# Cross attention: the last key rows as value vectors, joined to the value products once a group

## The chip, the core and the metric

One Trainium2 chip, one of its cores. The metric is the device time of one launch in microseconds (us). The kernel before takes 1339.12 us, the median of three runs (1337.34 to 1340.36).

## The reference

The kernel computes one perceiver block on 32 sequences of 32 tokens with 512 features: cross attention to a context, then self attention, then a mixture of experts. Only the cross attention is touched by the change:

```python
q = (x @ W_q).reshape(b, n, HEADS, DIM_HEAD)          # 8 heads of 64
k = (context @ W_k).reshape(b, j, HEADS, DIM_HEAD)    # context: 32 x 257 x 384
v = (context @ W_v).reshape(b, j, HEADS, DIM_HEAD)
sim = jnp.einsum('bihd,bjhd->bhij', q, k) * scale
sim = jnp.where(mask[:, None, None, :], sim, max_neg)
attn = jax.nn.softmax(sim, axis=-1)
out = jnp.einsum('bhij,bjhd->bihd', attn, v).reshape(b, n, INNER)
return out @ W_o + b_o                                # added to x
```

There are 257 keys: 2 x 128 and one more, the last row.

## The kernel before

**Precision and split.** Matrix products run on fp32r operands. Each fp32 operand is split into a high part, rounded by ScalarE as it copies, and a low part, the difference, taken by VectorE (or by GpSimd where both inputs are in SBUF). `products` (lines 40 to 45) then issues three matmuls: low by high, high by low, high by high. The names end in h and l: `ch`, `cl` the context of an item, `cTh`, `cTl` its transpose, `qkh`, `qkl` the queries multiplied by W_k, `pth`, `ptl` the transposed probabilities, `oh`, `ol` the output before W_v, `aoh`, `aol` the output before W_o.

**Order of the sums.** Keys and values are never formed. The queries are multiplied by W_k first (`absorb`, line 303), scores are taken against the transposed context (`scores`, 319), the probabilities weigh the context rows (`attend`, 347), and W_v comes last, per group (`values`, 363), then W_o (`project`, 377).

**Groups and items.** The 1024 tokens are 8 groups of 128, that is 4 sequences (items) each. An item has two row blocks s of 128 rows (even and odd heads by 32 tokens). Group 0 is written out, groups 1 to 6 are a hardware loop, group 7 is written out, since it also prepares the next stage. Before group 0 lies the head: layernorm of x, the transposes, all queries, the split weights, and the scores of items 0 and 1.

**The last row.** `attend` contracts over 256 keys with 6 matmuls for each third c of the features (two key blocks, three products), 18 an item, and adds the 257th key by one more matmul for each c (line 360): the stationary side is `last4`, four rows for high, low, high, low of the last context row, in a tile padded with zeros to 128 rows; the moving side is `p4`, the last probability of each row in four forms. `last4` comes through DRAM: in the head ScalarE and VectorE split the last rows of all items (lines 601 and 833), SP writes them to `last_dram` and reads them back, four rows an item (`load_last`, line 203). `p4` comes from `turn_probs` (line 335): two small transposes of the last column (line 344) beside four full ones (343), a copy on ScalarE (494) and a scaled sum on VectorE (706), behind the split of the other probabilities (493 and 704). `attend` waits for `p4_ready` and `last4_in`.

**What sets the order.** Each engine has its queue written out by hand, and engines wait for one another by semaphores. In a group TensorE runs: turn_probs(0), project of the group before, attend(0), turn_probs(1), scores(3), absorb(next, 0), attend(1), turn_probs(2), absorb(next, 1 and 2), attend(2), turn_probs(3), scores(next, 0), attend(3), scores(next, 1), values, scores(next, 2). VectorE, at the end of a group (lines 775 to 800): split_probs(3), masked_max(4) (the mask, line 639, two maxima, 646, and their negation, 650), x plus the bias of W_o (784), normalise(4) (a reciprocal, 656, and two scalings, 660), split_out(3) (711), masked_max(5), normalise(5), the split of the output before W_o (800). ScalarE there: split_probs, a context split (482), the exponentials (488), a split of the transposed context (478), split_out(3) (498). GpSimd takes the low parts of the context, transposed (863) and plain (867). SP issues every load. Item numbers 4 to 7 in a group are items 0 to 3 of the next.

**Weights.** W_o is loaded first and split in the head (`split_weights(2, ...)`, 618 and 845), W_v later and split in group 0 (555 and, on GpSimd, 878). `raw` tiles of both share memory with other tiles.

Of the kernel before, what the change touches and what calls it, by code (L numbers as in the profile page):

```python
# [105 lines left out]
def cross_attention(nc, ps, x_dram, ctxT, ctx, mask, wq, wkT, wv, wo, bo, ident_dram, rows_dram, last_dram, wq_next, wk_next, rel_bias, onehot_dram, nxt, x, ident, stats, free):  # L106
# [7 lines left out]
    woh, wol = sb("woh", [P, XP, D], F32R), sb("wol", [P, XP, D], F32R)  # L114
    aoh, aol = sb("aoh", [P, XP, P], F32R), sb("aol", [P, XP, P], F32R)
# [3 lines left out]
    last4 = sb("last4", [P, 2, CD], F32R)  # L119
    mask_all = sb("mask_all", [P, B * J], U8, 1)  # L120
    mask_bias = sb("mask_bias", [P, J], F32)
    p4_hi, p4 = sb("p4_hi", [4, 2 * P], F32R), sb("p4", [P, 2 * P], F32R)
    xb, bo_sb = sb("xb", [P, D], F32), sb("bo_sb", [P, D], F32)
    rows, stand = sb("rows", [4, 2], F32), sb("stand", [P, 1], F32)
# [9 lines left out]
    wo_raw = nc.alloc_sbuf_tensor_at("wo_raw", [P, XP, D], F32, offset=late)  # L134
# [5 lines left out]
    lasth, lastl = sb("lasth", [B, CD], F32R), sb("lastl", [B, CD], F32R)  # L140
# [11 lines left out]
    wv_raw = kept("wv_raw", [P, KC, D], F32)  # L152
# [7 lines left out]
    p4_ps = ps[0:4, 7, 0:2 * P]  # L160

    with semaphores(nc, "a_") as sem:
# [3 lines left out]
        wq_hi, wq_lo, wv_lo = sem("wq_hi"), sem("wq_lo"), sem("wv_lo")  # L166
        w_hi, w_lo, zeroed = sem("w_hi"), sem("w_lo"), sem("zeroed")
        last_hi, last_lo = sem("last_hi"), sem("last_lo")
# [3 lines left out]
        last4_in = [sem(f"last4_in{n}") for n in range(2)]  # L172
# [6 lines left out]
        inv_ready, prob_ready, pt_done, pt_hi, pt_lo, p4_hi_ready, p4_ready = (  # L179
            sem(n) for n in ("inv_ready", "prob_ready", "pt_done", "pt_hi", "pt_lo", "p4_hi_ready", "p4_ready"))  # L180
# [7 lines left out]
        with nc.Block() as block:  # L188
            @block.sync
            def _(sp):  # L190
# [12 lines left out]
                def load_last(g, b):  # L203
                    n = g * BPG + b
                    if not (isinstance(g, int) and n < 2):
                        sp.wait_ge(pv_done, sp.snap(n - 1))
                    sp.dma_start(last4[0:4, b % 2, :].bitcast(F32), last_dram[bass.ds(n, 1)].rearrange("a r c -> (a r) c")).then_inc(last4_in[b % 2], 16)
# [13 lines left out]
                sp.dma_start(rows[:, :], rows_dram).then_inc(const_in, 16)  # L221
# [1755 lines left out]
```

## Time and profile before

| | |
|---|---|
| median of 3 runs | 1339.12 us |
| the profiled execution | 1340.47 us, its span 1338.7 us |
| TensorE busy | 1280.7 us (96%), granted clock 0.988 of 2.4 GHz |
| VectorE, ScalarE, GpSimd busy | 1026.4, 752.4, 331.8 us |
| cross attention (with its head) | from 0 to about 346 us |
| self attention and mixture | the rest |

Durations in a profile are those of single instructions. Matmuls overlap, so the pace is read from the distance of starts and not from durations. An idle time in brackets names the last thing that the engine waited for. TensorE is PE, VectorE DVE, ScalarE ACT, GpSimd POOL, SyncE's queue SP.

### The profile page before, as it was taken

The page shows a single profiled execution, that of the slowest core. Times are in us where ns is not written, and L with a number is a line of the kernel's source. Part 1 is how long each engine was busy: PE and PEld are TensorE (multiplying, and loading weights), DVE is VectorE, ACT ScalarE, POOL GpSimd, SP SyncE. Part 2 cuts the span into 40 slices and gives each one's busy share as a digit, 9 for nine tenths or more (in the row PEclk, how much of TensorE's full clock was granted, in tenths as well). Part 3 has the DMA queues.
Part 4 walks back from the last instruction along what each step waited for, and adds up shares of the span by engine and source line. Part 5 has one row for each costly group of instructions (what it writes and reads, how often), then busy time and mean ns, then how long its engine had stood idle before and what let it go on. Part 6 is the DMA issues. An engine that isn't in the chain of part 4 may idle for free.

```text
span 1338.7 us, 21683 instructions
## 1 busy us (share of the span) xinstructions
PE 1280.7 (96%) x7914; PEld 1084.6 (81%) x7914; DVE 1026.4 (77%) x1394; ACT 752.4 (56%) x944; POOL 331.8 (25%) x207
## 2 busy tenths in 40 slices
PE   4999999998799999998999999999999999999996
PEld 3789999998688888785788888888888888888885
DVE  6567777776456566663898499999999999999994
ACT  3566566666244333432223287777777777777772
POOL 0354444441111121111331012222222222212212
PEclk9999999999899999998999999999999999999999
DMA  7233233231021110004411299999999999999971
GB/s 252 89 97 95 85 94 91 84 87 32 26 62 32 31 53 26 26 32 161 179 63 40 110 422 413 399 375 374 368 376 366 368 371 378 374 357 384 372 275 16
DMA packets 77070, 262.10 MB, mean 196 GB/s; under 512 B 6824, under 2 KB 40520, under 8 KB 52328
## 3 DMA queue, kind: packets, MB, share of 16 engines
q1 hardware_dynamic: 73448, 253.19, 51.2%
q0 software_dynamic: 3584, 8.39, 2.7%
q8 instruction: 25, 0.41, 0.1%
q14 instruction: 13, 0.11, 0.0%
HBM read 252.98 MB, written 8.59 MB: 195 GB/s over the span
## 4 chain that ended last, share of the span: by engine, by line
PE 51%; DVE 1%; issue 1%; ACT 0%; POOLq 0%; POOL 0%; DVEq 0%; ACTq 0%
PE ps L43 16%; PE ps L45 16%; PE ps L44 16%; PE ps L1553 2%; PE ps L1538 1%; DVE c_slots_lo L1804 0%; DVE c_best_at L1753 0%; DVE c_best L1755 0%; DVE c_htl L1799 0%; ACT c_wdh L1672 0%; ACT c_weh L1672 0%; POOLq L1416 0%; DVE c_score L1759 0%; DVE c_score L1726 0%; ACT c_hth L1678 0%
## 5 line engine op out<-in xcount | busy, mean ns | idle before, releaser
L1804 DVE TENSOR_TENSOR c_slots_lo<-c_slots,c_weh 128x2048 fp32r<-128x2048 f32 x128 | 287.6, 2287 | 9.3 <-ACT c_weh L1672 9.3
L1672 ACT ACTIVATE c_weh<-c_slots 128x2048 fp32r<-128x2048 f32 x128 | 238.0, 1910 | 2.6 <-PE ps L45 2.1
L43 PE MATMUL ps<-c_weh,c_xgtl 128*128 128x512 f32 x512 | 205.1, 401 | 0.0
L45 PE MATMUL ps<-c_weh,c_xgth 128*128 128x512 f32 x512 | 200.0, 391 | 0.0
L44 PE MATMUL ps<-c_slots_lo,c_xgth 128*128 128x512 f32 x512 | 199.6, 390 | 0.0
L1672 ACT ACTIVATE c_wdh<-c_slots 128x2048 fp32r<-128x2048 f32 x64 | 122.8, 1918 | 136.0 <-PE ps L45 136.0
L1804 DVE TENSOR_TENSOR c_slots_lo<-c_slots,c_wdh 128x2048 fp32r<-128x2048 f32 x64 | 146.2, 2284 | 0.0
L1898 POOL TENSOR_TENSOR c_pool_stand<-ident 128x1 f32<-128x1 f32 x16 | 31.7, 1980 | 351.3 <-DVE c_eo L1814 351.3
L45 PEld LDWEIGHTS ps<-c_weh,c_xgth 128*128 128x128 f32 x512 | 96.1, 188 | 20.7
L44 PEld LDWEIGHTS ps<-c_slots_lo,c_xgth 128*128 128x128 f32 x512 | 96.4, 188 | 18.4
L43 PEld LDWEIGHTS ps<-c_weh,c_xgtl 128*128 128x128 f32 x512 | 96.3, 188 | 18.0
L43 PE MATMUL ps<-c_wdh,c_htl 128*128 128x512 f32 x256 | 101.6, 397 | 1.8 <-DVE c_htl L1799 1.8
L45 PE MATMUL ps<-c_wdh,c_hth 128*128 128x512 f32 x256 | 101.4, 396 | 0.0
L44 PE MATMUL ps<-c_slots_lo,c_hth 128*128 128x512 f32 x256 | 101.2, 396 | 0.0
L863 POOL TENSOR_TENSOR cTl<-ctxT_raw,cTh 128x771 fp32r<-128x771 f32 x32 | 55.3, 1729 | 140.3 <-ACT cTh L478 140.3
L867 POOL TENSOR_TENSOR cl<-ctx_raw,ch 128x768 fp32r<-128x768 f32 x32 | 63.9, 1997 | 58.3 <-ACT ch L482 58.3
L488 ACT ACTIVATE prob<-prob,neg_max 128x257 f32<-128x257 f32 x64 | 32.2, 504 | 77.6 <-DVE neg_max L650 77.6
L43 PE MATMUL ps<-pth,cl 128*128 128x256 f32 x192 | 57.3, 298 | 9.6 <-DVE p L706 8.6
L43 PEld LDWEIGHTS ps<-c_wdh,c_htl 128*128 128x128 f32 x256 | 48.1, 188 | 13.9 <-DVE c_htl L1799 2.9
L1095 ACT ACTIVATE b_qkh<-ps 128x512 fp32r<-128x512 f32 x32 | 19.2, 598 | 70.7 <-PE ps L45 70.7
L1192 DVE TENSOR_TENSOR b_qkl<-ps,b_qkh 128x512 fp32r<-128x512 f32 x32 | 22.1, 692 | 47.6 <-ACT b_qkh L1095 47.6
L45 PEld LDWEIGHTS ps<-c_wdh,c_hth 128*128 128x128 f32 x256 | 48.1, 188 | 11.6
(283 smaller groups left out, 3479.3 us busy)
## 6 DMA issues: line engine op xcount, KB each, us to landing
c_slots<-in_wg SPq DMA_DIRECT2D x64, 1024.0 KB, 6.8
c_slots<-in_wu SPq DMA_DIRECT2D x64, 1024.0 KB, 6.9
c_slots<-in_wd SPq DMA_DIRECT2D x64, 1024.0 KB, 6.6
ctxT_raw<-in_ctxT SPq DMA_DIRECT2D x32, 385.5 KB, 3.3
ctx_raw<-in_ctx SPq DMA_DIRECT2D x32, 384.0 KB, 3.2
x<-in_x SPq DMA_DIRECT2D x8, 256.0 KB, 6.8
b_wqk_raw<-in_attn_wq SPq DMA_DIRECT2D x8, 256.0 KB, 3.0
b_wqk_raw<-in_attn_wk SPq DMA_DIRECT2D x8, 256.0 KB, 3.4
```

Of the source, the lines that this page charges most:

```text
L43: pe.matmul(out, wl, xh, start=start, stop=False)
L44: pe.matmul(out, wh, xl, start=False, stop=False)
L45: return pe.matmul(out, wh, xh, start=False, stop=stop)
L488: mm = act.activation(row, row, ACT.Exp, bias=neg_max[:, b % 2, s:s + 1], accum_out=sums[:, b % 2, s:s + 1])
L863: pool.tensor_tensor(cTl[:, b % 2, :, 0:J], ctxT_raw[:, b % 2], cTh[:, b % 2, :, 0:J].bitcast(F32), ALU.subtract).then_inc(ctxT_lo, 1)
L867: pool.tensor_tensor(cl[:, b % 2, :, :], ctx_raw[:, b % 2], ch[:, b % 2, :, :].bitcast(F32), ALU.subtract).then_inc(ctx_lo, 1)
L1095: act.activation(qkh[:, a, half * 512:(half + 1) * 512], ps[:, (6, 4)[a] + half, :], ACT.Copy).then_inc(qk_hi, 1)
L1192: dve.tensor_tensor(qkl[:, a, at], ps[:, (6, 4)[a] + half, :], qkh[:, a, at].bitcast(F32), ALU.subtract).then_inc(qk_lo, 1)
L1553: mm = pe.transpose(ps[:, 4, k * P:(k + 1) * P], h[:, n % 2, k * P:(k + 1) * P], ident[:, :])
L1672: act.activation(hi, slots[n][:, a], ACT.Copy).then_inc(we_hi[a], 1)
L1804: dve.tensor_tensor(slots_lo[n][:, a], slots[n][:, a], hi.bitcast(F32), ALU.subtract).then_inc(we_lo[a], 1)
L1898: pool.tensor_tensor(pool_stand[:, :], ident[:, 0:1], ident[:, 0:1], ALU.mult)
```

## The change

Three steps move and one is new.

1. In the head, the last context rows of all 32 items are transposed (three small transposes from `last_raw`), split, multiplied by W_v (9 matmuls of 512 columns, 32 output rows), split again and written to `last_dram` as [4, 32, 512]: high, low, high, low. TensorE waits for the last split (`lv_lo`) before group 0. W_v is therefore loaded and split in the place of W_o, and W_o in the place of W_v.
2. Per item, VectorE stores the scaled last probability four times in `last_prob` (8 elements), before it scales the other 256 columns. `turn_probs` does its four full transposes; `attend` has 18 matmuls and waits for `pt_lo` alone.
3. Per group, behind the fourth item's transposes, two small ones turn `last_prob` (16 columns), ScalarE and VectorE make `last_p`, and `spread_last` multiplies it by a 0/1 mask into `last_weights`: 16 partitions by 1024, zero where a row does not belong to the item. It stands between normalise(4) and split_out(3).
4. `values` adds one matmul with 16 contracted rows for each of its 8 outputs. SP loads 16 rows a group, after the values of the group before.

```diff
@@ SP
+def load_last_values(g):
+    if not (isinstance(g, int) and g == 0):
+        sp.wait_ge(wv_done, sp.snap(g + 0) if not isinstance(g, int) else g)
+    at = bass.ds(g * BPG, BPG) if isinstance(g, int) else bass.ds(sp.snap(g * BPG), BPG)
+    for r in range(4):
+        sp.dma_start(last_values[r * BPG:(r + 1) * BPG, :].bitcast(F32), last_dram[r, at, :]).then_inc(last_values_in, 16)
...
 def group(g, last):
+    load_last_values(g)
     if not last:
         load_ctxT(g, 6)
-    load_last(g, 2)
...
@@ TensorE, turn_probs, attend, values
-        mm = pe.transpose(p4_ps[:, s * P:(s + 1) * P], prob[:, b % 2, s, J - 1:J].to_broadcast([P, 4]), ident[:, :])
+    if b == BPG - 1:
+        for s in range(2):
+            mm = pe.transpose(last_ps[:, s * P:(s + 1) * P], last_prob[:, s].rearrange("p r b -> p (r b)"), ident[:, :])
...
-    pe.wait_ge(last4_in[par], (g * (BPG // 2) + b // 2 + 1) * 16)
-    pe.wait_ge(p4_ready, n + 1)
+    pe.wait_ge(pt_lo, n + 1)
...
-        mm = pe.matmul(out, last4[:, par, at], p4[:, :], start=False, stop=True)
...
+    pe.wait_ge(last_ready, g + 1)
+    pe.wait_ge(last_values_in, (g + 1) * 64)
...
+            mm = pe.matmul(ps[0:DH, 4 if s else 7, m * P:(m + 1) * P], last_values[0:4 * BPG, at],
+                           last_weights[0:4 * BPG, s, m].rearrange("p b i -> p (b i)"), start=False, stop=True)
@@ TensorE, head
 pe.wait_ge(q_copied, 2 * XP)
+for c in range(KC):
+    mm = pe.transpose(ps[:, 7, c * B:(c + 1) * B], last_raw[:, c * P:(c + 1) * P], ident[0:B, 0:B])
+mm.then_inc(last_turned, 1)
+pe.wait_ge(w_lo, 2)
+pe.wait_ge(lastT_lo, 1)
+for c in range(KC):
+    mm = products(pe, ps[0:B, 6, :], (lastTh[:, c, :], lastTl[:, c, :]), (wvh[:, c, :], wvl[:, c, :]), c == 0, c == KC - 1)
+mm.then_inc(lv_ps, 1)
+pe.wait_ge(lv_lo, 1)
 pe.wait_ge(const_in, 48)
 group(0, True, False)
+pe.wait_ge(wo_lo, 1)
@@ ScalarE
-    act.activation(p4_hi[:, :], p4_ps, ACT.Copy).then_inc(p4_hi_ready, 1)
+    if b == BPG - 1:
+        act.activation(last_p[:, :], last_ps, ACT.Copy).then_inc(last_p_hi_ready, 1)
...
 exponentials(0, 1)
+act.wait_ge(last_turned, 1)
+act.activation(lastTh[:, :, :], ps[:, 7, 0:KC * B].rearrange("p (c b) -> p c b", c=KC), ACT.Copy).then_inc(lastT_hi, 1)
 split_ctxT(0, 3)
+act.wait_ge(lv_ps, 1)
+act.activation(lvh[:, :], ps[0:B, 6, :], ACT.Copy).then_inc(lv_hi, 1)
 split_ctx(0, 1)
@@ VectorE
+    dve.tensor_tensor(last_prob[:, :, :, b % BPG], prob[:, par, :, J - 1:J].to_broadcast([P, 2, 4]),
+                      inv_sum[:, par, :].rearrange("p (s a) -> p s a", a=1).to_broadcast([P, 2, 4]), ALU.mult)
     for s in range(2):
-        row = prob[:, par, s, :]
+        row = prob[:, par, s, 0:J - 1]
...
-    dve.wait_ge(p4_hi_ready, g * BPG + b + 1)
-    dve.scalar_tensor_tensor(p4[0:4, :], p4_hi[:, :].bitcast(F32), rows[:, 1:2], p4_ps, ALU.mult, ALU.add).then_inc(p4_ready, 1)
+    if b == BPG - 1:
+        dve.wait_ge(last_p_hi_ready, g + 1)
+        dve.scalar_tensor_tensor(last_p[:, :], last_p[:, :].bitcast(F32), rows[:, 0:1], last_ps, ALU.mult, ALU.add).then_inc(last_p_ready, 1)
+
+def spread_last(g):
+    dve.wait_ge(last_p_ready, g + 1)
+    own = rows[:, 1:1 + BPG].rearrange("p (a b i) -> p a b i", a=1, i=1).to_broadcast([4 * BPG, 2 * XP, BPG, S])
+    turned = last_p[:, :].bitcast(F32).rearrange("p (q a i) -> p q a i", q=2 * XP, a=1).to_broadcast([4 * BPG, 2 * XP, BPG, S])
+    dve.tensor_tensor(last_weights[0:4 * BPG].rearrange("p s m b i -> p (s m) b i"), turned, own, ALU.mult).then_inc(last_ready, 1)
...
-    dve.tensor_tensor(xb[:, :], rows_of(g), bo_sb[:, :], ALU.add).then_inc(xb_ready, 1)
+    dve.tensor_tensor(rows_of(g), rows_of(g), bo_sb[:, :], ALU.add).then_inc(xb_ready, 1)
     if not last:
         normalise(g, 4)
+    spread_last(g)
     split_out(g, 3)
...
 masked_max(0, 1)
+dve.wait_ge(lastT_hi, 1)
+dve.tensor_tensor(lastTl[:, :, :], ps[:, 7, 0:KC * B].rearrange("p (c b) -> p c b", c=KC), lastTh[:, :, :].bitcast(F32), ALU.subtract).then_inc(lastT_lo, 1)
 normalise(0, 1)
+dve.wait_ge(lv_hi, 1)
+dve.tensor_tensor(lvl[:, :], ps[0:B, 6, :], lvh[:, :].bitcast(F32), ALU.subtract).then_inc(lv_lo, 1)
@@ GpSimd, group 0
-        pool.tensor_tensor(wvl[:, :, :], wv_raw[:, :, :], wvh[:, :, :].bitcast(F32), ALU.subtract).then_inc(wv_lo, 1)
+        pool.tensor_tensor(wol[:, :, :], wo_raw[:, :, :], woh[:, :, :].bitcast(F32), ALU.subtract).then_inc(wo_lo, 1)
```

The buffers `last4`, `p4`, `p4_hi` and `xb` go, and with them two memsets at the start; the sum of x and the bias of W_o is now written back into x.

## Rows read from the trace of the kernel before

**Rows 1.** Windows: busy us (instructions) by engine, granted clock, DMA share, GB/s.

```profile
163.00:197.00 34.00, 33.23 (x330) 31.51 (x329) 24.96 (x65) 20.27 (x44) 14.59 (x8) 1.00 0.32 93
318.00:325.00 7.00, 5.01 (x53) 4.74 (x51) 4.04 (x6) 6.76 (x10) 1.82 (x1) 0.76 0.02 4
```

**Rows 2.** Timeline of TensorE: start, us, engine, line, operation.

```profile
159.95 0.28 PE L43 MATMUL ps<-oh,wvl 128*64 128x128 f32 x1 [0.41 <-DVE ol L711]
...
190.00 0.28 PE L360 MATMUL ps<-p,last 128*128 128x256 f32 x1
...
190.82 0.28 PE L360 MATMUL ps<-p,last 128*128 128x256 f32 x1
...
198.86 0.34 PE L43 MATMUL ps<-cTh,qkl 128*128 128x258 f32 x1
```

**Rows 3.** Timeline: end of a group in the loop, until the values.

```profile
188.48 0.46 DVE L706 SCALAR_TENSOR_TENSOR p<-p_hi,rows,ps 4x256 fp32r<-4x256 f32 x1
...
188.52 2.32 POOL L867 TENSOR_TENSOR cl<-ctx_raw,ch 128x768 fp32r<-128x768 f32 x1 [3.83 <-ACT ch L482]
...
188.87 0.28 DVE L639 TENSOR_SCALAR mask_bias<-mask_all 128x257 f32 x1
...
190.13 0.75 DVE L650 TENSOR_SCALAR neg_max<-maxes 128x2 f32<-128x2 f32 x1
...
190.79 0.68 DVE L784 TENSOR_TENSOR xb<-x,bo_sb 128x512 f32<-128x512 f32 x1
...
192.04 0.17 DVE L656 RECIPROCAL inv_sum<-sums 128x2 f32<-128x2 f32 x1 [0.57 <-ACT prob L488]
...
192.24 0.62 DVE L660 TENSOR_SCALAR prob<-prob,inv_sum 128x257 f32<-128x257 f32 x2
...
192.83 1.66 POOL L863 TENSOR_TENSOR cTl<-ctxT_raw,cTh 128x771 fp32r<-128x771 f32 x1 [1.98 <-ACT cTh L478]
...
193.48 0.96 DVE L711 TENSOR_TENSOR ol<-ps,oh 128x768 fp32r<-128x768 f32 x1 [0.62 <-ACT oh L498]
...
194.49 0.28 PE L43 MATMUL ps<-oh,wvl 128*64 128x128 f32 x1 [0.38 <-DVE ol L711]
```

**Rows 4.** Timeline: second and third item of a group, three engines.

```profile
174.65 1.83 POOL L867 TENSOR_TENSOR cl<-ctx_raw,ch 128x768 fp32r<-128x768 f32 x1
...
175.89 0.75 DVE L639 TENSOR_SCALAR mask_bias<-mask_all 128x257 f32 x1
...
182.83 0.46 DVE L706 SCALAR_TENSOR_TENSOR p<-p_hi,rows,ps 4x256 fp32r<-4x256 f32 x1
...
183.39 0.36 PE L43 MATMUL ps<-pth,cl 128*128 128x256 f32 x1 [0.15 <-issue]
```

**Rows 5.** Waits, 62 to 332 us: us in total, times, longest.

```profile
PE ps L43 <- DVE p L706: 8.6, 12, 2.0
```

**Rows 6.** Groups by line: the last-row matmuls; busy us, mean ns, idle before.

```profile
L360 PE MATMUL ps<-p,last 128*128 128x256 f32 x96 | 27.5, 287 | 0.0
```

**Rows 7.** Timeline of the head and of group 0.

```profile
49.50 2.29 DVE L740 TENSOR_TENSOR wol<-wo_raw,woh 128x2048 fp32r<-128x2048 f32 x1 [1.00 <-ACT woh L526]
...
57.23 0.44 PE L343 MATMUL ps<-ident,prob 128*128 128x128 f32 x2 [0.68 <-ACT q_all L508]
...
59.09 0.50 ACT L488 ACTIVATE prob<-prob,neg_max 128x257 f32<-128x257 f32 x1
...
63.05 0.36 PE L43 MATMUL ps<-pth,cl 128*128 128x256 f32 x1 [2.05 <-DVE p L706]
...
70.96 0.36 PE L43 MATMUL ps<-pth,cl 128*128 128x256 f32 x1 [0.85 <-DVE p L706]
...
85.26 0.28 DVE L639 TENSOR_SCALAR mask_bias<-mask_all 128x257 f32<-128x257 uint8 x1
```

**Rows 8.** Two lines of GpSimd: ns min/median/max, first and last start.

```profile
L878 POOL TENSOR_TENSOR wvl<-wv_raw,wvh x1: 3488/3488/3488, 80.9 to 80.9; 128x1536 fp32r<-128x1536 f32 x1
...
L1898 POOL TENSOR_TENSOR c_pool_stand<-ident x16: 192/2099/2101, 811.5 to 1330.6; 128x1 f32<-128x1 f32 x16
```

More of the change, by code:

```diff
@@ L114, in cross_attention @@
     woh, wol = sb("woh", [P, XP, D], F32R), sb("wol", [P, XP, D], F32R)
+    turned = Map(nc, sb.offset)
+    lastTh, lastTl = turned("lastTh", [P, KC, B], F32R), turned("lastTl", [P, KC, B], F32R)
     aoh, aol = sb("aoh", [P, XP, P], F32R), sb("aol", [P, XP, P], F32R)
@@ L151, in cross_attention @@
     assert kept.offset <= TOP, kept.offset
-    wv_raw = kept("wv_raw", [P, KC, D], F32)
+    wo_raw = kept("wo_raw", [P, XP, D], F32)
     assert kept.offset <= SBUF_END, kept.offset
@@ L171, in cross_attention @@
         ctx_in = [sem(f"ctx_in{n}") for n in range(2)]
-        last4_in = [sem(f"last4_in{n}") for n in range(2)]
+        last_values_in = sem("last_values_in")
         ctxT_hi, ctxT_lo, ctx_hi, ctx_lo = (sem(n) for n in ("ctxT_hi", "ctxT_lo", "ctx_hi", "ctx_lo"))
@@ L242, in _ @@
                 sp.wait_ge(q_copied, 2 * XP)
-                sp.dma_start(wv_raw[:, :, :], wv.rearrange("(k p) n -> p k n", p=P)).then_inc(w_in[3], 16)
+                sp.dma_start(wo_raw[:, :, :], wo.rearrange("(k p) n -> p k n", p=P)).then_inc(w_in[3], 16)
+                sp.dma_start(rows[:, :], rows_dram).then_inc(const_in, 16)
                 load_ctxT(0, 5)
                 load_ctx(0, 3)
+                sp.wait_ge(lv_hi, 1)
+                for r in (0, 2):
+                    sp.dma_start(last_dram[r], lvh[:, :].bitcast(F32)).then_inc(last_out, 16)
+                sp.wait_ge(lv_lo, 1)
+                for r in (1, 3):
+                    sp.dma_start(last_dram[r], lvl[:, :].bitcast(F32)).then_inc(last_out, 16)
+                sp.wait_ge(last_out, 64)
                 def group(g, last):
+                    load_last_values(g)
                     if not last:
                         load_ctxT(g, 6)
-                    load_last(g, 2)
-                    if not last:
                         load_ctx(g, 4)
                         load_ctxT(g, 7)
-                    load_last(g, 3)
-                    if not last:
                         load_ctx(g, 5)
-                        load_last(g, 4)
                         load_ctx(g, 6)
-                        load_last(g, 5)
                         load_ctx(g, 7)
@@ L357, in attend @@
                         for jb in range(JB):
-                            products(pe, out, (ch[:, par, jb, at], cl[:, par, jb, at]), (pth[:, jb, :], ptl[:, jb, :]), jb == 0, False)
-                        mm = pe.matmul(out, last4[:, par, at], p4[:, :], start=False, stop=True)
+                            mm = products(pe, out, (ch[:, par, jb, at], cl[:, par, jb, at]), (pth[:, jb, :], ptl[:, jb, :]), jb == 0, jb == JB - 1)
                     mm.then_inc(pv_done, 1)
@@ L1929, in perceiver_block, with own_rows @@
     mixture(nc, ps, sg, su, sd, wg, wu, wd, xn_dram, out.rearrange("b s d -> (b s) d"), nxt, shared, x, ident, stats, nxt.xth, nxt.xtl, x_at, nxt.free)
+def own_rows():
+    rows = np.zeros((4, BPG, 1 + BPG), np.float32)
+    rows[2:, :, 0] = -1
+    rows[:, :, 1:] = np.eye(BPG)
+    return rows.reshape(4 * BPG, 1 + BPG)
 def bucket_onehot():
@@ L1967 @@
         "ident": np.eye(P, dtype=np.float32),
-        "rows": np.array([[0, 0], [-1, 0], [0, -1], [-1, -1]], np.float32),
+        "rows": own_rows(),
     }
```

76 lines of the change are left out of this document (29 added, 47 removed).

## The prediction

> **What bounds the kernel now.** I read the windows by stage first. The change touches the first stage alone, which ends near 346 us of 1338.7; there one group of four items takes 34.54 us (values from 159.95 to 194.49 [rows 2, 3]), and in a 34 us window of it TensorE is busy 33.23, VectorE 24.96, ScalarE 20.27 and GpSimd 14.59 us at full clock [rows 1]. So TensorE looks like the bound, and a removed matmul looks like its own length off the time. The second look says otherwise. In the loop TensorE has two places without slack: the third item's products wait for VectorE's p [rows 4], and the value products wait for the last low part of the output [rows 3]. Both are ends of long chains over VectorE, ScalarE and GpSimd that begin at an earlier result of TensorE. Over the stage only 8.6 us of waits stand against p [rows 5], but where a chain and the engine run level, TensorE's work between two such places is cover and not path.
>
> **What is removed, on TensorE.** Three matmuls an item, 96 in all [rows 6]. Seven matmuls take 0.82 us from one start to the next such start [rows 2], 0.117 each, so 0.36 an item and 11.3 in all (the 287 ns of the group row is latency and overlaps). Two small transposes an item, 64: they stream 128 columns and follow each other at no more than those 0.117, at no less than the 0.061 below; I take 0.11 each, 7.0, nearest to the other full transposes between them. **Added:** 16 transposes of the last columns, 1.8; 64 matmuls over 16 rows with 128 columns. No row shows one; from below it costs nothing, from above what its neighbours cost. 72 value matmuls fill the time from 194.49 to 198.86 [rows 2, 3], 0.061 each. I take the upper end, since output columns and stationary columns are those of the neighbours: 3.9 in all, 0.49 a group. In the head nine matmuls of 512 columns, an estimated twice 0.117 each, 2.1, and 0.3 of transposes. TensorE alone would gain 18.3 - 1.8 - 3.9 - 2.4 = 10.2 us.
>
> **What is removed and added beside it.** VectorE loses p's 0.46 (0.39 from start to start) on three items of four; in the fourth the same shape on 16 partitions stays, but the products no longer wait for it. ScalarE loses the copy ahead of it on the same three. VectorE gains per item a product of 8 elements: bounded by nothing and the 0.17 of the reciprocal [rows 3]; 0.09 from start to start. The probabilities are scaled over 256 instead of 257 columns, one element of 0.62 us for two: nothing. The DMAs of the last rows (32 small ones) become four a group; SP now waits at a group's start for the values of the group before. Behind that wait stands the load of the transposed context for the next group's third item, which needs a split that ScalarE issues only after it has taken the same values out of PSUM: no new delay, and no engine in these groups waits for a load. The added row loads have a group to land. The in-place residual plus bias has the shape of before: nothing.
>
> **The large addition is spread_last**, 16 partitions by 1024 elements, both inputs in SBUF. Such products take 0.68 at 512 elements [rows 3] and 2.29 at 2048 [rows 7]; on the line between them 1.22, so about 1.13 from start to start. It is at least the 0.68, at most, if it must wait as below, about 2.6. It stands right ahead of the last output split, on the chain that ends at the values.
>
> **The loop, followed along its chain,** as shifts against the start of the values of a group. Values +0.49; first turn -0.22; VectorE skips p before the third item's mask, -0.39: together -0.12. That shift passes through the softmax, the context split and GpSimd's 174.65 to 176.48, behind which VectorE's mask is stuck (0.75 instead of 0.28) [rows 3, 4]. So what TensorE and VectorE save before 176.5 in between is lost in this wait. At the third item p is gone from the chain, -0.39 (183.39 becomes 182.88), and its products are shorter: -0.87 at their end. TensorE would have been there 1.25 earlier than now by its own work; it waits. From there to the values: VectorE is stuck behind GpSimd until 190.88, then adds the bias, scales, 192.86 [rows 3]. The last-column product adds 0.09 and spread_last 1.13: free at 194.0 where now the split starts at 193.48, waiting for ScalarE. Half the addition is hidden by that wait, 0.52 is not, and the three matmuls fewer and p gone from this item gain nothing. A group gains 0.87 - 0.52 = 0.35. If a term is off by its bounds (last-column product 0 to 0.17, spread_last 0.68 to 1.3, 16-row matmuls 0 to 0.49) a group gains between 0.2 and 1.4.
>
> **The head.** Now group 0 starts at 57.23, when the last queries are copied [rows 7]. After it, ScalarE copies the turned rows behind the exponentials that end near 59.6 [rows 7]; they come some 0.7 earlier, because the weight split at 49.50 has 1536 elements instead of 2048 and the mask stands behind it. So: 58.9, plus 0.2 and 0.3 for the two small splits, 2.1 and 0.4 latency for the nine matmuls, 0.6 and 0.7 for their two splits: 63.1, 5.9 us late. Most is cover: item 0's products start at 63.05 now, having waited 2.05, and their chain no longer waits for ScalarE, so they start near 65.9; item 1's, at 70.96 now after 0.85, start near 72.3, +1.4. In group 0 GpSimd splits 2048 instead of 1536 elements, 4.6 instead of 3.49 from 80.9 on [rows 8]. Started 1.4 + 0.5 later it ends near 87.4, while the fourth mask, now at 85.26 [rows 7] and 1.1 later by then, stands behind it: +0.9. With 0.36 off and 0.52 on as in the loop the first values start +2.5.
>
> **The sum.** +2.5, then six intervals of -0.35 (-2.1), then the last group: the same savings, no GpSimd in the tail, so the shorter products count there and spread_last is mostly under ScalarE's copy, -1.1 by the same terms; its values +0.5. Together -0.2 us. The profiled execution took 1340.5 (span 1338.7), so 1340.3 by the sum; the median of the runs lies 1.4 below it, which gives **1339.0**. No change that can be told: 0.2%, 2.7 us, is about what a measurement of this kernel can tell.
>
> **Rivals.**
> *TensorE is the bound after all:* every matmul gone counts and spread_last hides. 10.2 less: 1329. For it speaks the 98% in the window; against it, that both waits per group end with VectorE. 0.10.
> *The tail has more cover:* spread_last costs no more than ScalarE's copy hides, as its lower bound would. Then a group gains 0.87, 4 us over the stage: 1335. 0.17.
> *GpSimd gets the port first (slower).* GpSimd and VectorE exclude each other here: a product of GpSimd on one column takes 192 ns or 2.1 us, the length of VectorE's two-input product [rows 8], and VectorE's 2-element scale takes 0.75 where GpSimd runs [rows 3]. GpSimd's context split starts at 192.83, when VectorE ends its scaling at 192.86, and the added product pushes spread_last just past that. If GpSimd gets in, spread_last waits to 194.3, 1.47 more a group, seven groups: +10, 1349. Against it: at 188.52 GpSimd had started ahead of VectorE's mask at 188.87, and it was GpSimd that took 2.32 instead of 1.83; VectorE, busy up to its next instruction, kept the port. It decides from the point at which GpSimd starts before VectorE's scaling does (0.25 us of margin). 0.15. The Trainium skill (SBUF — State Buffer, "Who interferes with whom") says that a VectorE instruction with two SBUF inputs contends with a GpSimd one that reads SBUF, and that whoever issues first holds the pair for the whole instruction; by it spread_last is such an instruction, and the last-column product too. The one-column rows agree.
> *The head costs its stall and the clock (slower).* From 56.5 to 63.1 TensorE would work 2.7 us. From 318 to 325, where TensorE has little to do in group 7, the granted clock is 0.76 [rows 1], at 1.2 GHz for part of it. At that level the 18 matmuls of the first scores take up to 0.117 more each, 2.1; with the nine in the head at most 4.2. I take +3: 1342. 0.18; the same can hit or miss group 0 elsewhere, in either kernel.
> *Forecast:* 0.40.
>
> **Range and chances.** The forecast's own range is 1336 to 1342. To leave out no more than 2 in 10 it goes to 1333.5, past the second rival, and up to 1348.5, nearly to the third. Faster by over 0.2% (under 1336.4): both fast rivals and a little of the forecast, 0.31. Slower: the port, two thirds of the head, some of the forecast, 0.34. Same: 0.35.
>
> **What would show it.** Values starts of the loop 34.2 us apart (now 34.54), TensorE waiting there about 1.7 us for the output split; the third item's products right behind the low part; spread_last 1.2 long and GpSimd's split after it lengthened by about 1.1; the first turn near 63, first values near 93.4. Spread_last at 2.5 or more means the port; intervals near 33 us mean that TensorE bounds; TensorE at 1.2 GHz near 60 the fourth rival. The forecast is wrong if the first stage ends more than 2.7 us from where it does now.

## The result, and the profile after

| | before | after |
|---|---|---|
| median (lowest to highest, 4 runs each) | 1338.23 us (1333.08 to 1340.36) | 1413.4 us (1412.57 to 1414.64) |
| profiled span | 1338.7 us | 1410.8 us |
| granted clock over the span | 0.988 | 0.951 |

The change makes the kernel slower: ratio 1.0568, 95% interval 1.0544 to 1.0592, some 75 us. The forecast was no difference, 1339.0 us. Three views of the kernel after say where the time lies. The first is the waits of TensorE (waiting operation, what it waited for, us in all, times, longest):

```profile
PE ps L43 <- DVE ol L738: 24.9, 8, 3.3
...
PE ps L43 <- DVE ptl L723: 4.6, 2, 2.4
...
PE ps L43 <- DVE lastTl L876: 2.5, 1, 2.5
```

The waits for p (8.6 us [rows 5]) are gone, as forecast, but for 4.6 us in the last group, now for the low part ptl itself. Instead TensorE waits 24.9 us for the last low part of the output. The timeline of VectorE, GpSimd and TensorE at the end of a group shows why:

```profile
179.59 0.17 DVE L673 RECIPROCAL inv_sum<-sums 128x2 f32<-128x2 f32 x1 [0.57 <-ACT prob L502]
...
179.87 0.61 DVE L679 TENSOR_SCALAR prob<-prob,inv_sum 128x256 f32<-128x256 f32 x2
180.40 2.70 DVE L733 TENSOR_TENSOR last_weights<-last_p,rows 16x1024 fp32r<-16x1024 f32 x1
183.03 0.94 DVE L738 TENSOR_TENSOR ol<-ps,oh 128x768 fp32r<-128x768 f32 x1
...
180.37 1.66 POOL L891 TENSOR_TENSOR cTl<-ctxT_raw,cTh 128x771 fp32r<-128x771 f32 x1 [1.97 <-ACT cTh L492]
181.98 2.79 POOL L895 TENSOR_TENSOR cl<-ctx_raw,ch 128x768 fp32r<-128x768 f32 x1
...
184.10 0.27 PE L43 MATMUL ps<-oh,wvl 128*64 128x128 f32 x1 [3.29 <-DVE ol L738]
```

Read it against [rows 3]. GpSimd starts 0.03 us ahead of spread_last (line 733), and spread_last lasts 2.70 us where it takes 1.20 undisturbed (in the last group); what was 0.38 us of idle time ahead of the values is 3.29.

The second part is what the values do then. The windows of the kernel after, from the start of the values at 184.10 (us, busy and instructions of five engines, granted clock, DMA share, GB/s):

```profile
184.10:186.10 2.00, 2.00 (x24) 1.71 (x24) 1.84 (x9) 0.00 (x1) 0.67 (x1) 0.99 0.09 21
186.10:196.10 10.00, 10.00 (x68) 8.59 (x67) 2.40 (x7) 3.01 (x7) 1.73 (x1) 0.50 0.37 116
196.10:198.10 2.00, 2.00 (x17) 2.00 (x17) 0.43 (x1) 0.00 (x0) 0.00 (x0) 0.95 0.04 8
```

At 0.50 TensorE works at 1.2 GHz instead of 2.4. Every group has such a stretch behind the idle time. The 10 us shown are the shortest; in the group before, the stretch is the whole of this window:

```profile
141.70:155.30 13.60, 13.60 (x88) 11.96 (x86) 3.70 (x13) 3.01 (x7) 1.73 (x1) 0.50 0.33 91
```

In the last three groups it is some 16 us and more. From 100 to 300 us the granted clock is 0.84 (1.00 before). And around each matmul over 16 rows (line 377) TensorE stops. Its timeline, a group earlier:

```profile
142.26 0.31 PE L45 MATMUL ps<-oh,wvh 128*64 128x128 f32 x1
142.50 0.36 PE L377 MATMUL ps<-last_weights,last_values 16*64 16x128 f32 x1
142.79 0.37 PE L43 MATMUL ps<-oh,wvl 128*64 128x128 f32 x1
142.96 0.31 PE L44 MATMUL ps<-ol,wvh 128*64 128x128 f32 x1
```

From 142.26 to 142.96 are three steps, 0.70 us; at this clock the other value products follow each other at 0.107, so three would be 0.32.

**The balance of one interval** (values to values): 43.5 us after (140.60 to 184.10), 34.54 before. From the start of the values to the next first turn TensorE needs 14.85 us (140.60 to 155.45) instead of 6.65 (159.95 to 166.60), +8.2; idle time ahead of the values +2.9; all the rest of the group 25.36 instead of 27.51, -2.15. The removed matmuls are in that last number. The values of the first group start 6.3 us later (97.17 against 90.88), those of the last 67.1 us later (400.33 against 333.24).

### The profile page after: what moved, and what is told of

Same layout as the page of the kernel before. It is cut to its first block, busy times and chain, and to the rows that moved or that the text cites. A ratio compares the mean times of both kernels' runs of the same rounds, so it can differ in the third digit from the quotient of the medians.

```text
span 1410.8 us, 21520 instructions
## 1 busy us (share of the span) xinstructions
PE 1330.5 (94%) x7846; PEld 1120.0 (79%) x7846; DVE 1047.2 (74%) x1409; ACT 747.1 (53%) x921; POOL 338.7 (24%) x207
## 4 chain that ended last, share of the span: by engine, by line
PE 45%; issue 3%; DVE 2%; ACT 0%; POOLq 0%; DVEq 0%; POOL 0%; ACTq 0%
PE ps L43 14%; PE ps L45 14%; PE ps L44 14%; PE ps L1581 2%; DVE c_best_at L1781 1%; PE ps L1566 0%; DVE c_slots_lo L1832 0%; DVE c_best_at L1784 0%; DVE c_best L1783 0%; DVE c_hs L1772 0%; DVE c_score L1787 0%; DVE c_htl L1827 0%; ACT c_wdh L1700 0%; ACT c_weh L1700 0%; POOLq L1444 0%
## 5 line engine op out<-in xcount | busy, mean ns | idle before, releaser
L895 POOL TENSOR_TENSOR cl<-ctx_raw,ch 128x768 fp32r<-128x768 f32 x32 | 69.4, 2169 | 63.8 <-ACT ch L496 63.8
L43 PE MATMUL ps<-oh,wvl 128*64 128x128 f32 x192 | 60.2, 317 | 24.9 <-DVE ol L738 24.9
L43 PEld LDWEIGHTS ps<-oh,wvl 128*64 128x64 f32 x192 | 38.4, 200 | 32.8 <-issue 20.9
L43 PE MATMUL ps<-cTh,qkl 128*128 128x258 f32 x192 | 61.8, 322 | 0.0
```

The costliest lines, as they stand in the source:

```text
L43: pe.matmul(out, wl, xh, start=start, stop=False)
L895: pool.tensor_tensor(cl[:, b % 2, :, :], ctx_raw[:, b % 2], ch[:, b % 2, :, :].bitcast(F32), ALU.subtract).then_inc(ctx_lo, 1)
```

## The experiments

Each was timed beside the kernel before on the same chip; ratios are to it.

**1. Spreading ahead of the scaling.**

```diff
+spread_last(g)
 if not last:
     normalise(g, 4)
-spread_last(g)
 split_out(g, 3)
```

> spread_last is put ahead of normalise(4), where GpSimd is idle. Theory A (the port wait of spread_last and the TensorE idle it makes are the main cost, the half clock behind it included): spread_last takes 1.2 instead of 2.70 us, the idle ahead of the values falls from 3.3 to under 1.2 us, the values then run at full clock (about 0.06 between their matmuls instead of 0.107), the loop's interval falls from 43.5 to about 37 us, the whole to about 1361. Rival B (the clock falls because the 16-row matmuls thin out TensorE's work, whatever the idle): the values stay at half clock and only the idle goes, 2.5 us a group, to about 1393. Rival C: the scaling is now what GpSimd locks out, and the idle stays near 3 us: no change.

1411.49 us, ratio 1.0551 (1.0492 to 1.0609): nothing gained, as rival C had it. The spreading takes 1.21 us now, but the scaling behind it meets GpSimd. VectorE and GpSimd of this kernel:

```profile
179.18 3.65 DVE L679 TENSOR_SCALAR prob<-prob,inv_sum 128x256 f32<-128x256 f32 x2
182.75 0.94 DVE L738 TENSOR_TENSOR ol<-ps,oh 128x768 fp32r<-128x768 f32 x1
...
179.21 1.66 POOL L891 TENSOR_TENSOR cTl<-ctxT_raw,cTh 128x771 fp32r<-128x771 f32 x1 [1.97 <-ACT cTh L492]
180.82 1.85 POOL L895 TENSOR_TENSOR cl<-ctx_raw,ch 128x768 fp32r<-128x768 f32 x1
```

Two scalings of together 0.61 us last 3.65: the first 1.83, to just behind the end of GpSimd's first subtraction, the second 1.89, to just behind the end of its second. TensorE idles 4.17 us ahead of the values. Shifting VectorE's work by an instruction only changes which of them is locked out.

**2. The matmuls over 16 rows contracted over 128,** with zeros in the other rows.

```diff
-mm = pe.matmul(out, last_values[0:4 * BPG, at], last_weights[0:4 * BPG, s, m], start=False, stop=True)
+mm = pe.matmul(out, last_values[:, at], last_weights[:, s, m], start=False, stop=True)
```

> The matmul of the last rows contracts over 128 rows, 112 of them zeros written once in the head; nothing else differs. Theory D (a switch between 128 and 16 contracted rows costs, not the matmul): the 0.53 us from the start ahead of a 16-row matmul to the start behind it becomes 0.21 at half clock, so 8 x 0.32 = 2.6 us a group and 21 us in all go, to about 1392; the idle ahead of the values stays at 3.3. Rival (the cost is that of one more matmul with other operands, or of a weight load from a tile just written): no change, 1413.

1364.16 us, ratio 1.0199 (1.0167 to 1.0231): 49 us less than the change, and 28 less than expected, since the expectation left the half clock as long as it was. The idle time of 3.29 us is still there; the added matmul keeps the pace of its neighbours, and the half clock lasts 3.4 us where it lasted 10 and more. Its windows from the start of the values:

```profile
171.32:175.32 4.00, 4.00 (x41) 4.00 (x42) 3.29 (x13) 1.83 (x5) 0.76 (x2) 0.57 0.53 161
175.32:185.32 10.00, 10.00 (x94) 9.37 (x93) 4.78 (x17) 3.75 (x9) 1.67 (x1) 1.00 0.20 57
```

**3. The eight matmuls over 16 rows together,** behind the 72 others, so that there are two stops a group instead of sixteen.

```diff
-    products(pe, out, (wvh[:, c, at], wvl[:, c, at]), (oh..., ol...), c == 0, False)
-mm = pe.matmul(out, last_values[0:4 * BPG, at], last_weights[0:4 * BPG, s, m], start=False, stop=True)
+    products(pe, out, (wvh[:, c, at], wvl[:, c, at]), (oh..., ol...), m == 0 and c == 0, False)
+for m in range(XP):
+    for s in range(2):
+        mm = pe.matmul(out, last_values[0:4 * BPG, at], last_weights[0:4 * BPG, s, m], start=False, stop=m == XP - 1)
```

> The eight 16-row matmuls of a group are issued one behind the other after the 72 of 128 rows. Theory D: two switches a group instead of 16: the group's values end some 2.3 us earlier (7 of 8 pairs of switches gone), 18 us in all, to about 1395. Rival (each 16-row matmul is dear by itself, about 0.4 us more than its neighbours): no change.

1364.32 us, ratio 1.0191 (1.016 to 1.0221): the same as with zeros, and again some 30 us less than expected, for the same reason. So it is not 16 rows as such that cost, but going to and fro. One group of this kernel is an exception to what the others show of the clock. Behind the same 3.29 us of idle time it stays at 2.4 GHz:

```profile
214.15:222.15 8.00, 8.00 (x103) 7.84 (x104) 4.67 (x15) 3.03 (x8) 2.40 (x2) 1.00 0.43 121
```

**4. Together, and the spreading behind the last split.** TensorE waits for it only ahead of the eight.

```diff
-spread_last(g)
 split_out(g, 3)
+spread_last(g)
@@ TensorE, values: moved from its start to ahead of the eight
 pe.wait_ge(last_ready, g + 1)
 pe.wait_ge(last_values_in, (g + 1) * 64)
```

> As the one before, and spread_last stands behind split_out(3), TensorE waiting for it only ahead of the eight 16-row matmuls. Theories A and D together: the idle ahead of the values is as short as in the kernel before (0.4 us), no half clock in the loop, an interval of 33.5 to 34.5 us; the whole at 1335 to 1345, near the kernel before. If the clock falls for another reason (B), the values run at 0.107 and the whole stays above 1360.

1338.75 us, ratio 1.0008 (0.9989 to 1.0026): the whole loss is gone, and the clock is 1.00 from 100 to 300 us. The intervals are 33.9 us. What is still idle ahead of the values (ScalarE, VectorE, TensorE), and then the eight matmuls over 16 rows with the first score behind them:

```profile
193.58 0.83 ACT L494 ACTIVATE cTh<-ctxT_raw 128x771 fp32r<-128x771 f32 x1
194.32 0.79 ACT L515 ACTIVATE oh<-ps 128x768 fp32r<-128x768 f32 x1
...
195.14 0.96 DVE L740 TENSOR_TENSOR ol<-ps,oh 128x768 fp32r<-128x768 f32 x1 [0.54 <-ACT oh L515]
...
196.16 0.28 PE L43 MATMUL ps<-oh,wvl 128*64 128x128 f32 x1 [1.23 <-DVE ol L740]
...
200.62 0.69 PE L379 MATMUL ps<-last_weights,last_values 16*64 16x128 f32 x8
201.25 0.39 PE L43 MATMUL ps<-cTh,qkl 128*128 128x258 f32 x1
```

From the first of the eight to the score are 0.63 us, the way back included: together they keep nearly the pace of the others. TensorE still waits 0.85 us longer than before [rows 3], in the end for ScalarE, which takes a context ahead of the output.

**5 and 6. The same matmuls in the kernel before.** Its value products get one more matmul behind every nine, over 16 rows (5) or 128 (6), of two parts of the tile `p4`; both add that product to the output. Nothing else of the change is in them.

```diff
+mm = pe.matmul(out, p4[0:16, 0:DH], p4[0:16, P:2 * P], start=False, stop=True)
@@ in kernel 6
+mm = pe.matmul(out, p4[0:128, 0:DH], p4[0:128, P:2 * P], start=False, stop=True)
```

> The kernel before, with one more matmul over 16 rows behind every 9 of the value products (8 a group, 64 in all; they multiply two parts of the tile p4 and add that product to the output). Nothing else of the change is in it: the idle time ahead of the value products stays near 0.4 us. Theory (the stop between 128 and 16 rows has a price of its own, and the fall of the clock comes from the idle time): in the run with the eight together one such stop cost about 0.3 us at full clock (start to start 0.15 into it and 0.62 behind the last eight, 0.06 being the pitch), so 8 of them cost 1.5 to 2.5 us a group, 12 to 20 us in all, and the clock stays at 1.00 between 100 and 300 us. Rival (thinly fed products bring the half clock by themselves): the value products take 9 to 11 us instead of 4.4, the scores behind them 4.0, and the kernel is slower by 50 us or more. Second rival (the stop costs only at the half clock): within 5 us of before.

> The same 64 added matmuls with the same columns, but contracted over all 128 rows of the tile. Theory: each costs the pitch of its neighbours, 0.06 us, so 0.5 us a group and 4 us in all; the difference to its twin over 16 rows is the price of the row count alone. Rival (any matmul on other tiles costs this, whatever its rows): as slow as its twin.

Over 16 rows: 1355.03 us, ratio 1.0134 (1.0091 to 1.0176), intervals 37.19 us. Over 128: 1340.51, ratio 1.0008 (0.9987 to 1.0028), 35.00. The added matmuls cost 0.46 us a group, the row count 2.19 more, 0.27 for each. TensorE of kernel 5:

```profile
163.89 0.22 PE L45 MATMUL ps<-oh,wvh 128*64 128x128 f32 x1
164.04 0.27 PE L375 MATMUL ps<-p 16*64 16x128 f32 x1
164.24 0.27 PE L43 MATMUL ps<-oh,wvl 128*64 128x128 f32 x1
164.34 0.23 PE L44 MATMUL ps<-ol,wvh 128*64 128x128 f32 x1
```

0.45 us for three steps of 0.06. The clock stays at 1.00 from 100 to 300 us: the stops do not bring it down.

**7. A copy of the spreading in the kernel before,** of constants into a tile that nobody reads.

```diff
 normalise(g, 4)
+own = bo_sb[0:16, 0:BPG].rearrange("p (a b i) -> p a b i", a=1, i=1).to_broadcast([16, 2 * XP, BPG, S])
+turned = bo_sb[0:16, 0:2 * P].rearrange("p (q a i) -> p q a i", q=2 * XP, a=1).to_broadcast([16, 2 * XP, BPG, S])
+dve.tensor_tensor(spare[0:16], turned, own, ALU.mult)
 split_out(g, 3)
```

> The kernel before, with a copy of the spreading multiplication (16x1024 out, two inputs in SBUF, here from the constant tile bo_sb into a spare tile that nobody reads) between the scaling of the probabilities and the last split of the attention output, in the 7 groups that have a next one. No matmul is added. Theory: it finds GpSimd's subtraction (from 192.83, 1.66 us) running, takes 2.7 us, and holds the split back by 2.0 us or more, so TensorE idles 2.4 to 3.3 us ahead of the value products, and that alone brings the half clock: 14 to 20 us of idle time, and 2 to 5 us a group of slow products and scores, 30 to 55 us in all, with the clock under 0.97 between 100 and 300 us. Rival (the idle time alone does not bring the clock down, the thin products do): 14 to 20 us slower, clock 1.00. Second rival (VectorE has room): no change.

Missed: 1340.89 us, ratio 1.0022 (1.0 to 1.0044), intervals 34.90 us. VectorE came first, and GpSimd's subtraction took 2.67 us instead of 1.66, which nobody waits for:

```profile
191.53 0.17 DVE L657 RECIPROCAL inv_sum<-sums 128x2 f32<-128x2 f32 x1 [0.57 <-ACT prob L489]
...
192.26 1.20 DVE L790 TENSOR_TENSOR spare<-bo_sb 16x1024 fp32r<-16x1024 f32 x1
...
192.32 2.67 POOL L867 TENSOR_TENSOR cTl<-ctxT_raw,cTh 128x771 fp32r<-128x771 f32 x1 [1.98 <-ACT cTh L479]
```

From the start of the reciprocal GpSimd starts 0.79 us later here and 0.78 in the kernel after; the spreading 0.73 later here and 0.81 there. The product of the last column, which stands between them there and adds 0.09 to the path, turned the order.

**8. Two repairs in version 4:** ScalarE splits the output ahead of the next transposed context; in the head the last rows are turned and multiplied earlier, in banks 4 and 5.

```diff
 exponentials(g, 4)
-split_ctxT(g, 6)
 split_out(g, 3)
+split_ctxT(g, 6)
@@ TensorE, head
+    mm = pe.transpose(ps[:, 4, c * B:(c + 1) * B], last_raw[:, c * P:(c + 1) * P], ident[0:B, 0:B])
 scores(0, 0)
 queries(1, 3)
+    mm = products(pe, ps[0:B, 5, :], (lastTh[:, c, :], lastTl[:, c, :]), (wvh[:, c, :], wvl[:, c, :]), c == 0, c == KC - 1)
 scores(0, 1)
-pe.wait_ge(lv_lo, 1)
@@ TensorE, group 0
+pe.wait_ge(lv_lo, 1)
 attend(g, 0)
```

> The version with the eight together and the spreading behind the split (1338.75 us), with two moves more. ScalarE splits the third item's output ahead of the next transposed context, where the idle 1.23 us ahead of the value products had its cause (the split began at 194.32, right behind that context's 0.83 us). In the head the last rows are turned into bank 4 ahead of the first scores and multiplied into bank 5 ahead of the second, and only the first attention product waits for their split. Theory: 0.7 us a group in 7 groups, 5 us, and 4 to 6 us in the head: 1327 to 1331, ahead of both kernels. Rival (what stands ahead of the value products is VectorE's scaling, and the head's columns are missing elsewhere): 1335 to 1340.

Missed: 1340.92 us, ratio 1.0019 (1.0 to 1.0038). In the loop the idle time ahead of the values fell to 0.60, but GpSimd's subtraction moved along with ScalarE's split, started at 195.58 ahead of the spreading at 195.78, and held that for 2.53 us; the later mask and output split then kept the next turn waiting 0.65, and the interval is 34.17. In the head the products are done, and TensorE stands all the same:

```profile
56.87 0.28 PE L45 MATMUL ps<-cTh,qkh 128*128 128x258 f32 x1
62.40 0.87 PE L345 MATMUL ps<-ident,prob 128*128 128x128 f32 x3 [5.25 <-issue]
```

"issue" names no releaser. What is left ahead of group 0 is the wait for the constants, and `rows` is the last of them, loaded behind W_o since the change: issued at 56.66, it lands 5.6 us later. Experiment 10 tries it.

**9. Experiment 7 with three small products ahead of the copy,** to let GpSimd be first.

```diff
 normalise(g, 4)
+for k in range(3):
+    dve.tensor_tensor(spare[32:64, 0, 0, 8 * k:8 * k + 8], bo_sb[32:64, 0:8], bo_sb[32:64, 8:16], ALU.mult)
+dve.tensor_tensor(spare[0:16], turned, own, ALU.mult)
```

> The kernel before with the copy of the spreading multiplication again, and three multiplications of 32x8 elements ahead of it on VectorE, which let it start some 0.3 us later. Without them it started 0.06 us ahead of GpSimd's subtraction (192.26 against 192.32), took 1.20 us, and GpSimd's took 2.67 in place of 1.66; the kernel was 0.2% slower. Theory: now GpSimd is first, the copy takes 2.5 to 2.8 us, TensorE idles 2.2 to 3.3 us ahead of the value products, and that idle time alone brings the half clock, with no matmul over 16 rows anywhere: 14 to 20 us of idle time and 1.5 to 5 us a group of slow products and scores, 25 to 55 us in all. Rival (idle time alone leaves the clock where it is): 14 to 20 us, clock 1.00 between 100 and 300 us. Second rival (the two never lock one another out; the first case was chance): within 5 us of the run without the three.

1380.79 us, ratio 1.0337 (1.0308 to 1.0365): 43 us for four useless instructions a group. VectorE, GpSimd and TensorE, and below them the windows from the values on:

```profile
168.67 1.61 DVE L789 TENSOR_TENSOR spare<-bo_sb 32x8 fp32r<-32x8 f32 x1
170.28 1.76 DVE L789 TENSOR_TENSOR spare<-bo_sb 32x8 fp32r<-32x8 f32 x1
...
172.06 1.21 DVE L792 TENSOR_TENSOR spare<-bo_sb 16x1024 fp32r<-16x1024 f32 x1
...
168.60 1.66 POOL L869 TENSOR_TENSOR cTl<-ctxT_raw,cTh 128x771 fp32r<-128x771 f32 x1 [1.97 <-ACT cTh L479]
170.22 1.81 POOL L873 TENSOR_TENSOR cl<-ctx_raw,ch 128x768 fp32r<-128x768 f32 x1
...
174.19 0.37 PE L43 MATMUL ps<-oh,wvl 128*64 128x128 f32 x1 [4.35 <-DVE ol L712]
```

```profile
174.19:178.19 4.00, 4.00 (x37) 4.00 (x38) 2.56 (x12) 1.83 (x5) 0.76 (x1) 0.50 0.39 136
178.19:180.19 2.00, 2.00 (x27) 2.00 (x27) 0.00 (x0) 0.00 (x0) 0.97 (x1) 0.69 0.00 0
```

The place differs from what I expected: the first product of 32x8 elements was caught behind the first subtraction (1.61 us), the second behind the second (1.76), and the copy itself took 1.21. The cause is the one expected, 0.07 us too late. It also shows the clock by itself: with no matmul over 16 rows, the idle time of 4.35 us is followed by some 5 us at 1.2 GHz. Its interval of 40.73 us (174.19 to 214.92) is 5.8 longer than the 34.90 of experiment 7: 3.5 of it more idle time (4.35 against 0.82), 2.3 the clock.

**10. Version 4 with the head of 8, and `rows` loaded in its old place.**

```diff
 sp.dma_start(last_raw[:, :], ctx[:, J - 1]).then_inc(last_in, 16)
+sp.dma_start(rows[:, :], rows_dram).then_inc(const_in, 16)
...
 sp.dma_start(wo_raw[:, :, :], ...).then_inc(w_in[3], 16)
-sp.dma_start(rows[:, :], rows_dram).then_inc(const_in, 16)
```

> The version with the eight together and the spreading behind the split (1338.75 us), with the head alone changed: the last rows are turned and multiplied earlier in banks 4 and 5, and the small table of rows is loaded in the place that it had before, not behind the output weights, since the first group waits for it (in the last run TensorE stood from 57.15 to 62.40 us with every product done). Theory: the first group's turn starts at 58.5 to 59.5 (57.23 before, 63.73 in the version with its own head) and the first value products at 89.5 to 91; 4 to 5 us faster than that version, so 1333 to 1335. Rival (the first group waits for a transfer of the context or for its own splits, not for this): 1337 or more.

1334.83 us, ratio 0.9986 (0.9969 to 1.0003). Group 0 starts 3.24 us earlier than in 8:

```profile
59.16 0.60 PE L345 MATMUL ps<-ident,prob 128*128 128x128 f32 x4
...
64.47 0.55 PE L43 MATMUL ps<-pth,cl 128*128 128x256 f32 x1 [2.55 <-DVE ptl L727]
```

So the small load had been the wait. But the first values start at 93.03 (expected 89.5 to 91; version 4 94.34, before 90.88): the head still loses 2.1 us. Item 0's products wait for VectorE's split, 1.4 us later than before. What sets the 2.1 is the fourth mask, held by GpSimd's split of W_o:

```profile
82.93 4.62 POOL L910 TENSOR_TENSOR wol<-wo_raw,woh 128x2048 fp32r<-128x2048 f32 x1 [1.90 <-ACT woh L545]
...
85.45 2.25 DVE L660 TENSOR_SCALAR mask_bias<-mask_all 128x257 f32<-128x257 uint8 x1
```

It ends at 87.70, against 85.54 before [rows 7]. The first values then stand behind 3.23 us of idle time, TensorE is at 1.2 GHz for part of what follows, and the first interval is 35.44 us where the others are 33.97. The 95% interval of the ratio reaches 1, so this version is not shown to be faster than before.

**11 and 12. The spreading ahead of the scaling, with ScalarE's new order,** so that GpSimd starts behind both; in 11 on the eight together and the head of 10, in 12 on the changed kernel otherwise as it is, with its matmuls over 16 rows apart.

```diff
 exponentials(g, 4)
-split_ctxT(g, 6)
 split_out(g, 3)
+split_ctxT(g, 6)
@@ VectorE
+spread_last(g)
 normalise(g, 4)
-spread_last(g)
```

> The same head, the eight together, ScalarE's split of the third item ahead of the next transposed context, and the spreading ahead of the scaling of the probabilities. Theory: GpSimd's subtraction then starts behind the scaling (195.3 or later), the spreading finds the port free at 193.1 and takes 1.20 us, and the split of the output is done at 196.0; TensorE idles 0.6 to 0.9 us ahead of the value products and nothing is late behind them: 33.5 to 33.9 us a group, 1330 to 1333 in all, ahead of before by 0.3% or more. Rival (the scaling is pushed into GpSimd's subtraction, as in the run with the spreading ahead and the old order, 4.2 us of idle time): 1350 or more.

> The changed kernel (its head too), its matmuls over 16 rows still one behind every nine, with ScalarE's split and the spreading moved as in the last kernel, so that the idle time ahead of the value products is gone and nothing else. Theory (three losses: the stops between row counts, the idle time, and the half clock that the idle time brings, which doubles the rest): without the idle time the clock stays at 1.00, the eight stops cost 2.1 to 2.5 us a group, intervals of 35.7 to 36.5 us, 1355 to 1362 in all. Rival (the thin pattern brings the half clock by itself in this kernel): intervals of 40 or more, 1385 or more.

11: 1335.97 us, ratio 0.9999 (0.9985 to 1.0013), missed: 1330 to 1333 was expected. Most intervals are 33.8 us but two are 35.2; in these the clock fell in mid-group, where the only wait of TensorE since the values was one of 0.41 us:

```profile
116.40:119.80 3.40, 3.40 (x18) 3.34 (x17) 2.48 (x4) 1.48 (x4) 1.44 (x1) 0.52 0.46 127
```

12: 1360.87 us, ratio 1.0166 (1.0133 to 1.0199), as expected: idle time 1.14, intervals 35.84, clock 1.00. Only its group 0 begins behind 2.35 us of idle time, and that one interval, with the same instructions, is 41.18. Its windows: one from the first values, and one from the third at full clock.

```profile
96.60:110.10 13.50, 13.37 (x88) 11.49 (x89) 4.57 (x14) 3.01 (x7) 4.53 (x3) 0.50 0.30 89
...
173.75:200.00 26.25, 25.83 (x257) 23.59 (x258) 17.76 (x48) 14.20 (x31) 11.11 (x7) 1.00 0.32 91
```

So the half clock costs 5.3 us where the stops are, and lasts 13.5 us; without the stops it cost 2.3 and lasted some 5 with TensorE at work (experiment 9).

## Why the prediction was wrong

**What held.** p's waits are gone and the third item's products follow their low part; the rest of a group is 2.15 us shorter; spread_last is 1.20 us where nothing disturbs it (1.22 by the line through two lengths). With the losses below taken out (version 4) the change is worth 0.6 us an interval where I had 0.35, and the head takes it back. That its 1338.75 lies by my 1339.0 is chance: in version 4 the spreading stands elsewhere, and neither the gain nor the head is what I had.

**The price of the matmul over 16 rows: the step that failed.** I bounded it by 0 and its neighbours' 0.061 and called that the upper end. It costs 0.06 and 0.27 more (experiments 5 and 6), 2.65 us a group instead of 0.49, some 21 us in all instead of 3.9; at 1.2 GHz the stop is 0.38. The row that says so was in the trace of before, and I took the wrong neighbours. The queries times W_k contract over 64 rows, between products over 128 (TensorE, kernel before):

```profile
175.31 0.28 PE L45 MATMUL ps<-cTh,qkh 128*128 128x258 f32 x1
175.51 0.33 PE L43 MATMUL ps<-qh,wkl 64*128 64x128 f32 x2
...
176.79 0.28 PE L45 MATMUL ps<-qh,wkh 64*128 64x128 f32 x2
177.00 0.39 PE L43 MATMUL ps<-pth,cl 128*128 128x256 f32 x1
177.23 0.28 PE L44 MATMUL ps<-ptl,ch 128*128 128x256 f32 x1
```

Going in, 0.20 us where 0.117 is the pace, 0.08 too much; coming back, 0.21 where two small ones take 0.11, and then 0.23 for 0.117, 0.21 too much: 0.29 for one way in and out. Eight of these would be 2.3 us a group. The Trainium skill (TensorEngine Tiling (Array Packing), "Key Properties") says that a change of tiling mode, not of the tile alone, drains TensorE. If a plain matmul over 16 rows is such a change, it pays two drains between matmuls over 128. The trace agrees as far as a stop each way goes, at 0.29 us a pair here and 0.27 in experiments 5 and 6; that the stop is a drain, no row shows.

**The port: the rival that I gave 0.15.** Its mechanism and the first wait came true: spread_last waits 1.5 us (2.70 for 1.20), where I had +1.47. Its condition was wrong. I set the limit at a GpSimd start ahead of VectorE's scaling, because at 188.52 VectorE had seemed to keep the port from one instruction to the next. GpSimd started 0.50 us behind the scaling, and got in: what counts is who is first at the next instruction that needs the port, and the margin was 0.03 us one way (after) and 0.06 the other (experiment 7), not 0.25. I had written that the added product pushes spread_last just past GpSimd, and did not give that the weight. Nor is the idle time 1.47 longer but 2.9. From the reciprocal to the values are 4.51 us instead of 2.45, 2.06 more: the port's 1.5, and 0.5 of the spreading that nothing hides, as I had it. And TensorE is done 0.85 us earlier against the reciprocal, with the matmuls gone, which became waiting too. The Trainium skill (SBUF — State Buffer, "Who interferes with whom") says that whoever issues first holds the shared ports for its whole instruction and that the other is fully blocked; the trace agrees on both orders (GpSimd 1.66 to 2.67 in experiment 7, VectorE 1.20 to 2.70 after the change).

**The clock: not in the forecast for the loop.** I had it as a rival in the head alone. It is the largest part of the loss, some 5.5 us a group (the same instructions from the values to the turn take 14.8 us on average after the change and 9.33 in experiment 12), and it comes with the idle time: the stops alone leave it at 1.00 (experiment 5), the idle time alone brings it down (9), and with both it stays down more than twice as long. That is why taking away either one (2 or 3 against the row count, 12 against the port) gives back some 50 us of 75, and why no sum of single prices would have found it.

**The head.** First turn 64.91 (63.1 forecast), first values +6.3 (+2.5). 2.9 of the 6.3 is the port's idle time. Of the late turn, the nine products run at half clock behind 2.50 us of waiting, and take 3.8 us from 59.65 on where I had 2.1 and 0.4 of latency. That is the sign that I gave for the rival of the head and the clock (0.18), whose +3 is near the 3.4 left; so two of the rivals came true together. The load of `rows` behind W_o was a wait that I did not see. Issued at 58.9, it lands 5.9 us later, level with the last split (64.79), so in this kernel alone it hardly counts; it does once the split is early (experiments 8 and 10).

**The sum.** By the spans the loss is 72.1 us: 6.3 up to the first values, 60.8 over the seven intervals, 5.0 behind the last values. Of the 60.8, idle time ahead of the values is 18.2 (six times 2.9 and, in the last group, 0.8). From the values to the next turn TensorE needs 56.9 more; seven times 2.65, or 18.6, is the price of the added matmuls and their stops by experiments 5 and 6, and the other 38.3 is put down to the clock. The rest of the groups gives back 14.3.

**What stays open.** What exactly decides on the clock. One group of experiment 3 kept 2.4 GHz behind 3.29 us of idle time, and in two groups of experiment 11 it fell with no wait longer than 0.42 us since the values. Nor was it tried whether the few us at half clock shrink when the idle time lies elsewhere in the group. Of the port, three kernels show the same where GpSimd has two subtractions in a row: the VectorE instruction that waits gets in between them, and the next one waits for the second (after the change, where the spreading took its turn and the second subtraction lasted 2.79 us; experiments 1 and 9, where what got in was short and the second lasted 1.85 and 1.81). Whether it is always so, they can't say.

## What to carry to other kernels

Price a matmul by its neighbours only if it contracts over as many rows as they do; look for places in the trace where the row count changes, and group or pad the odd ones. Where an addition stands between an engine's instructions and another engine shares its port, compare the start times to some hundredths of a microsecond in both orders before giving a chance: 0.09 us of useful work decided over 1.5 us a group. Removed TensorE work turns into idle time when the next operand is late, and idle time ahead of a thin stretch of matmuls can cost more at the lower clock than the work that was removed.

## What was not expected of the hardware

- A matmul over 16 rows between matmuls over 128 costs 0.27 us above its columns at full clock, 0.38 at 1.2 GHz.
- Behind 3.3 to 4.4 us of idle time TensorE ran at 1.2 GHz for 3.4 to 5.4 us of work where the products were dense (experiments 2 and 9), for 10 to 17 where the row count changed every nine (after). In experiment 12 the 13.5 us at 1.2 GHz followed 2.35 us of idle time, and none followed 1.14. One group of experiment 3 had 3.29 us of idle time and stayed at 2.4 GHz.
- Two products of 32x8 elements on VectorE took 1.61 and 1.76 us, each held by one subtraction of GpSimd (experiment 9); two scalings with one tile in SBUF each as input, 0.61 us together, took 3.65 (experiment 1).
